# A recommendation tower whose layers h1 and h2 are computed in two halves of 64 output columns

**Profile.** The page is one execution under the profiler, slowest core; times in us unless marked ns, Lnnn a source line. Parts: engine busy times, 40 slices in busy tenths (PEclk is TensorE's granted clock), DMA queues, the critical chain, the costliest instruction groups (busy, mean ns, idle before and its releaser), DMA issues.

```text
span 479.5 us, 5682 instructions
## 1 busy us (share of the span) xinstructions
PE 399.4 (83%) x2246; PEld 159.9 (33%) x2246; DVE 289.4 (60%) x275; ACT 116.1 (24%) x261; POOL 192.7 (40%) x196
## 2 busy tenths in 40 slices
PE   0061221699899999999999999999999999999977
PEld 0050000333333333443434234433342344334355
DVE  1011000199697897777777778686869786866500
ACT  1000000003143132423231323232323331423332
POOL 5777777066474665545453645363000000000000
PEclk9995555699999999999999999999999999999989
DMA  3168970096777959574956496459545873000000
GB/s 89 18 143 185 231 165 7 2 221 164 168 137 180 218 94 248 131 169 74 229 113 173 79 222 167 122 92 213 156 119 94 204 191 85 11 1 0 1 1 2
DMA packets 57357, 58.93 MB, mean 123 GB/s; under 512 B 38673, under 2 KB 44305, under 8 KB 57330
## 3 DMA queue, kind: packets, MB, share of 16 engines
q1 hardware_dynamic: 51186, 56.97, 49.8%
q0 software_dynamic: 6144, 1.59, 4.1%
HBM read 56.43 MB, written 2.10 MB: 122 GB/s over the span
## 4 chain that ended last, share of the span: by engine, by line
PE 80%; issue 15%; another core or an unknown queue 3%; ACT 1%; DMA 0%; SPq 0%
PE ps_x L301 46%; PE ps_b L301 14%; PE ps_tower L301 9%; PE ps_turn L301 5%; PE ps_tower L307 3%; PE ps_turn L346 2%; PE ps_turn L354 1%; ACT G L507 0%; DMA id_sb<-ident 0%; ACT x_rows L487 0%; ACT x_sb L477 0%; ACT x_sb L482 0%; ACT h L533 0%; ACT h L540 0%
## 5 line engine op out<-in xcount | busy, mean ns | idle before, releaser
L278 DVE TENSOR_TENSOR Z<-A,ps_b 128x1024 f32<-128x1024 f32 x192 | 223.1, 1217 | 73.5 <-PE ps_b L301 49.0
L157 POOL DMA_INDIRECT x_rows<-tbl,ids_sb x192 | 192.5, 1003 | 139.3 <-DVE Z L278 72.5
L301 PE MATMUL ps_x<-Z,w_sb 128*64 128x512 f32 x768 | 188.8, 602 | 0.0
L271 DVE TENSOR_TENSOR Z<-A,C 128x1024 f32<-128x1024 f32 x48 | 56.6, 1221 | 42.8 <-issue 28.7
L301 PE MATMUL ps_b<-x_sb,pick_sb 64*128 64x512 f32 x256 | 72.0, 640 | 0.0
L301 PEld LDWEIGHTS ps_x<-Z,w_sb 128*64 128x64 f32 x768 | 46.2, 136 | 75.0 <-issue 59.2
L307 PE MATMUL ps_tower<-id_sb 128*128 128x128 f32 x86 | 16.5, 332 | 58.7 <-issue 58.7
L301 PE MATMUL ps_x<-Z,w0s_sb 128*64 128x512 f32 x192 | 50.6, 618 | 12.3 <-issue 12.3
L494 ACT ACTIVATE x_diag<-ps_turn,mask_sb 128x192 f32<-128x192 f32 x128 | 50.8, 608 | 39.5 <-PE ps_turn L354 36.8
L477 ACT COPY x_sb<-ps_x 128x512 f32<-128x512 f32 x16 | 9.4, 586 | 143.0 <-PE ps_x L301 136.7
L283 DVE TENSOR_REDUCE z_q<-x_sb 128x32 f32<-128x512 f32 x16 | 10.9, 679 | 45.3 <-ACT x_sb L477 45.3
(11 more groups left out here) (32 smaller groups left out, 95.6 us busy)
## 6 DMA issues: line engine op xcount, KB each, us to landing
A<-x_scratch SPq DMA_DIRECT2D x48, 512.0 KB
C<-x_scratch SPq DMA_DIRECT2D x48, 512.0 KB
x_rows<-tbl,ids_sb POOLq DMA_INDIRECT x192
x_quarters<-x_scratch SPq DMA_DIRECT2D x16, 128.0 KB
x_scratch<-x_rows SPq DMA_DIRECT2D x7, 192.0 KB
w_sb<-w SPq DMA_DIRECT2D x2, 384.0 KB
x_scratch<-x_rows SPq DMA_DIRECT2D x11, 64.0 KB
wt_sb<-wt SPq DMA_DIRECT2D x1, 512.0 KB
```

The costliest lines, as they stand in the source:

```text
L157: pool.indirect_dma_start(out=x0_rows[t % 2][:, f * D:(f + 1) * D], out_offset=None, in_=tables[f], in_offset=bass.IndirectOffsetOnAxis(ap ...
L271: nc.vector.tensor_tensor(Z[s % ZR][:, :], A[u % AS][i][:, :], C[i][:, :], ALU.mult).then_inc(z_ready, 1)
L278: nc.vector.tensor_tensor(Z[s % ZR][:, :], A[u % AS][i][:, :], ps_b[j % 2][:, :], ALU.mult)\
L301: return nc.tensor.matmul(out, lhsT, rhs, start=start, stop=stop)
```

**Timings so far.**

| what | value |
|---|---|
| median of three runs | 481.65 us |
| the profiled execution: time, and its span | 481.3 us, 479.5 us |
| busy: TensorE, VectorE, ScalarE, GpSimd | 399.4, 289.4, 116.1, 192.7 us |
| TensorE matmul records | 2246 |
| 110 to 195 us: TensorE, VectorE busy of 85 | 82.45, 72.68 us |
| 195 to 285 us: TensorE, VectorE busy of 90 | 90.00, 69.67 us |
| 375 to 455 us: TensorE, VectorE busy of 80 | 80.00, 56.95 us |
| 455 to 479.5 us: TensorE, ScalarE busy of 24.5 | 18.00, 8.23 us |
| granted TensorE clock, 195 to 455 us | 1.00 of full speed |

**Reference program.**

```python
e = stack([tbl_f[ids[:, f]] for f in range(24)], axis=1)          # 1024 x 24 x 16
for W in (W0, W1, W2):                                             # Xk starts as e
    Xk = einsum('bfd,bhd,fho->bod', e, Xk, W.reshape(24, H_prev, 64))
    outs.append(Xk.sum(axis=2))
z = concatenate(outs, axis=1)                                      # 1024 x 192
h = concatenate([z, dense_ctx], axis=1)                            # 1024 x 208
h = maximum(h @ W_top1 + b_top1, 0)                                # 208 x 512: h1
h = maximum(h @ W_top2 + b_top2, 0)                                # 512 x 256: h2
y = h @ W_top3                                                     # 256 x 1
```

**Change tried.** Each matmul of h1 and h2 that wrote 128 partitions of the bank is replaced by two, which write partitions 0 to 63 and 64 to 127 from 64 columns of the weights each, over the same rows. The order is first half, second half for each term of the sum, and the semaphore is raised by the last one.

```diff
-                ps = banks[m % len(banks)][:, 0:GROWS]
-                mm(ps, wt1a_sb[:, 128 * m:128 * (m + 1)], z1_dense[:, :], True, False)
-                mm(ps, wt1b_sb[:, 128 * m:128 * (m + 1)], z23[:, :], False, True).then_inc(h1_summed, 1)
+                ps = banks[m % len(banks)]
+                for k, (weights, rows) in enumerate(((wt1a_sb, z1_dense), (wt1b_sb, z23))):
+                    for e in range(2):
+                        at = 128 * m + 64 * e
+                        last = mm(ps[64 * e:64 * (e + 1), 0:GROWS], weights[:, at:at + 64], rows[:, :], k == 0, k == 1)
+                last.then_inc(h1_summed, 1)
...
                 for k in range(M1 // 128):
-                    last = mm(banks[m % len(banks)][:, 0:GROWS], wt2_sb[:, k, 128 * m:128 * (m + 1)],
-                              h1[k][:, :], k == 0, k == M1 // 128 - 1)
+                    for e in range(2):
+                        at = 128 * m + 64 * e
+                        last = mm(banks[m % len(banks)][64 * e:64 * (e + 1), 0:GROWS], wt2_sb[:, k, at:at + 64],
+                                  h1[k][:, :], k == 0, k == M1 // 128 - 1)
                 last.then_inc(h2_summed, 1)
```

**Effect.** Run time went down by 1.6%.

The changed kernel took 474.52 us, median of four runs (473.02 to 475.29), against 482.12 us of the kernel before; the ratio is 0.9844 with a 95% interval of 0.9806 to 0.9882. Timed once more beside the last experiment, the same pair gave 476.24 against 481.15 us, ratio 0.9909 (0.9881 to 0.9937). So the two gains measured are 7.6 and 4.9 us. The profiled execution after the change took 473.02 us, its span 471.2 us.

The account below looks back on a forecast made before the run. TensorE, busy throughout 195 to 285 us, was taken to bound groups 0 to 2; 2.8 us gained there, less 0.2 to 0.8 lost in the last tower, gave about 2 us gained: 479.6 us, range 476.9 to 482.8.

Parts of the forecast that it names:

- TensorE bounds groups 0 to 2, so what a block loses comes off the end.: Tower matmuls of groups 0 to 2: TensorE busy all 90.00 us from 195 to 285, so savings shorten the kernel directly.
- An h1 block costs 1.12 us now and an h2 block 1.98.: Full-width tower blocks: 1.07 and 1.93 us start to start, plus the longer cross pair behind (1.08 against 1.03).
- A pair over 256 rows costs 0.47 us.: Each new pair of 64-column matmuls: half a cross pair's 0.935 us, between candidates 0.435 and 0.51.
- 0.06 to 0.08: Excess in us of a 0.935 us cross pair over four times a z3 pair's 0.218, possibly paid once per pair.
- Three groups gain 2.8 us.: Groups 0 to 2: four h1 blocks gain 0.18 us each, two h2 blocks 0.10, 0.9 us per group.
- The last tower loses 0.2 to 0.8 us.: Group 3's tower, alone at the end: sixteen pairs replace matmuls of about 0.46 us each, losing 0.2 to 0.8 us.
- The other side, 487 us, if a pair paid an overhead twice.: Pairs cost 0.595 us: each group loses 1.1 us, the last tower 2.2, about 487 us; chance of slower 0.13.

Follow-up runs that it names:

- the last experiment: Matmuls halved in groups 0 to 2 only, run side by side with the whole change, against the kernel before: 475.94 us, ratio 0.9891.
- halves in turn: All blocks halved as in the change, but all terms of the lower half come before those of the upper: 483.38 us in one run.

**Why the forecast of 479.6 us was too high.**

The main cause of the measured outcome is the change of weight shape at the edges of each tower block. TensorE's stream between 195 and 455 us consists mostly of pairs with 128 x 64 weights, and every full-width block between two of them cost about 0.34 us for going to 128 x 128 weights and back. Halved, the h1 and h2 blocks have their neighbours' shape. A group then takes 92.25 us from its first h1 block to the next group's, where it took 94.18: 1.93 us, 5.8 for three groups. That it is the shape and not the halving was shown by a kernel with no halved matmul at all: with five of six blocks moved beside transposes, whose weights are 128 x 128 too, a group took 92.60 us and the kernel 475.24 us against 480.86.

The traces show where that time lies: 0.10 us ahead of the block, 0.20 in it and 0.04 behind it, in h1 blocks and in h2 blocks alike. And they show the weight loads held back: in the changed kernel the load for a block begins 0.42 us before its matmul, during the cross pair ahead; at full width it begins only with its matmul, after 0.81 us without a load. The Trainium skill, TensorEngine Tiling (Array Packing), Tiling Modes (Key Properties), states of such a step: "Changing tiling mode (not just tile) drains the TensorE". The held-back load agrees with that; the drain itself has no record of its own in the trace, so how the 0.34 us divide into draining and loading is not shown.

Point by point:

- *TensorE bounds groups 0 to 2, so what a block loses comes off the end.* Right. From 195 to 285 us it was busy for all 90.00 us before and after, and the group's period fell by what the blocks gained: three h1 blocks at 0.34 us, two h2 blocks at 0.35, and at 0.19 one h1 block behind a `ps_b` pair, which keeps a change of shape on that side, make 1.91 us.
- *An h1 block costs 1.12 us now and an h2 block 1.98.* Here the forecast failed first. It counted the block and the longer cross pair behind it, but not the 0.10 us ahead of it. The two cross pairs ahead took 1.87 us; this was read as 0.935 us a pair, a property of cross pairs, while 0.10 of it was the edge to the full-width block. After the change the same two pairs take 1.77.
- *A pair over 256 rows costs 0.47 us.* The second miss, from the same reading: half of 0.935 carried a share of that edge, 0.025 us, into the price of each new pair, and a little of the edge from the transposes to the first of the two cross pairs. Measured it is 0.87 us for two and 1.72 for four, 0.43 each, which is the lower bound that the z3 block had given (0.435). The trace of before has a cross pair that stands between z3 blocks, which are halved already, and takes 0.86 us from its start to the next, twice 0.43 (the two lines below). The "0.06 to 0.08" that the forecast found on top of four times 0.218 was 0.06 by its own rows, and was the edges. At 0.43 a pair, h1 blocks save 0.25 and h2 blocks 0.26 even by the forecast's own count of 1.12 and 1.98, and 0.34 and 0.35 with the edge ahead (what lies behind the block measured 0.04, not 0.05).

```profile
199.57 1.03 PE L301 MATMUL ps_x<-Z,w_sb 128*64 128x512 f32 x4
200.43 1.04 PE L301 MATMUL ps_tower<-G,w_sb 128*64 128x128 f32 x16
```

- *Three groups gain 2.8 us.* They gained 5.8 us; the term was half its size. The sign was right because the counted block times held most of the edge, but the forecast did not name the edge, and it had an h1 block gain 0.18 us and an h2 block 0.10 where both gain the same.
- *The last tower loses 0.2 to 0.8 us.* It gained 0.05: 8.50 us for 8.55 from the first h1 block to the y block. With halves in the last tower alone the kernel took 481.65 us against 480.86, ratio 1.0015 (0.9979 to 1.0052). There the blocks stand beside their own width in either form, or behind idle time, and the full-width passes already followed each other at 0.43 us a matmul; the forecast took 0.46 from a record that holds the entry after an idle time.
- *The other side, 487 us, if a pair paid an overhead twice.* No pair paid any: 0.43 us over 256 rows is about twice the 0.218 of a z3 pair over 128.

The rest of the 8.3 us between the two first spans (479.5 and 471.2 us) is not the change. Of it 1.3 us are the clock at the end: before, it was granted at 0.50 of full speed from 461.6 to 464.9 us, and the work from the first `ps_turn` block behind the last unit to the last tower's h1, untouched by the change, took 7.94 us, after the change 6.65; a kernel whose code up to there is that of before (halves in the last tower only) took 6.65 too, at full clock. Another 1.2 us had passed before the first changed block. The two traces run in step up to 187.01 us; then TensorE in the kernel before stood for 0.95 us ahead of a block of `ps_turn` matmuls, for a copy of ScalarE that began at 189.27 us, and at 188.11 in the other:

```profile
189.83 0.93 PE L301 MATMUL ps_turn<-x_diag,x_rows 128*64 128x104 f32 x16 [0.95 <-ACT G L507]
```

From there on everything lies 1.16 us later. The change's second trace has such a wait too (1.07 us at the same place), so it belongs to the run and not to the kernel; what made ScalarE late stays open. So the 5.8 us from the traces lie between the 7.6 us first measured and the 4.9 us (476.24 against 481.15) of the repeat. They are inside the interval of the first (5.7 to 9.4 us) and 0.1 us outside that of the second (3.0 to 5.7 us).

**What to carry to other kernels.**

Look at the weight shapes of neighbouring matmuls, not only at how full the array is: a full-width block put into a stream of half-width pairs cost 0.34 us here, with two matmuls and with four, so short blocks suffer most. Split such a block to its neighbours' shape, or put it beside others of its own; where the blocks stood among their like, splitting all six gave 0.05 us. To price it from a trace, compare the whole stretch, from before the neighbour ahead to after the neighbour behind, since the edge hides partly in the neighbours.

**What the runs showed of the hardware.**

- Two halves do not have to alternate in the program to run side by side. With all terms of the lower half issued before those of the upper, an h1 block of two matmuls a half still took 0.87 us, the same as with the halves alternating, and the records of wt1a of both halves stand ahead of those of wt1b. With four matmuls a half the two no longer met fully, and a group took 94.22 in place of 92.25 us, about 1 us per h2 block. The Trainium skill, TensorE: Matmul & The Clock Gate, Part 3: Packing small matmuls (The mechanism), says that matmuls start in strict program order; by the starts recorded here they do so within a half only, and the measurement decides. When they end is not shown, as ends are modelled.
- An edge costs less where another one was there already: the h1 block behind a `ps_b` pair (64 x 128 weights) gained only 0.19 us. The step from `ps_b` to it is a change of shape in both forms, and the pair of `ps_b` ahead took 1.06 us from start to next start in both (215.79 to 216.85 before, 214.28 to 215.34 after).
- The clock at the end is a matter of the run. The same idle times of 0.6 to 0.7 us of TensorE preceded a fall of the granted clock to 0.50 (1.2 GHz) in the trace of before and in two others (blocks beside the transposes, halves in turn), and no fall in the other five. One of these, with halves in the last tower only, has the code of before up to there. With the blocks beside the transposes it was at 0.50 from 454.4 to 461.0 us, longer than before, and the work from the first `ps_turn` block to the last tower's h1 took 9.43 us (452.94 to 462.37), against 7.94 before and 6.65 without a fall.
